# Routing weights of six stored expert pairs: copied by DMA instead of spread by a TensorE product

## What was changed

For stored pairs 6 to 11 the spread product of TensorE is left out. SyncE's queue loads the two rows of weights of pair q from the scratch, each repeated over 64 partitions, into the room of the kept up product of pair q - 5, once GpSimd's product of that pair has read it. Each pair takes two transfers, placed in the queue behind the loads of pairs 15, 17, 20, 23, 27 and 29. VectorE's product of such a pair now reads both operands from SBUF and writes the same PSUM bank as before.

```diff
-SPREADS_BEHIND = {9: (1,), 10: (2,), 11: (3,), 12: (4,), 13: (5,), 16: (6,), 18: (7,), 20: (8,), 23: (9,), 26: (10,), 30: (11,)}
+SPREADS_BEHIND = {9: (1,), 10: (2,), 11: (3,), 12: (4,), 13: (5,)}
+TURNED_UP_TO = 5
+STORED_SPREADS = {15: 6, 17: 7, 20: 8, 23: 9, 27: 10, 29: 11}
...
+        def stored_spread(q):
+
+            return up_of(q - TURNED_UP_TO)
...
+            def load_stored_spread(q):
+                sp.wait_ge(*gated_done(q - TURNED_UP_TO))
+                for k in range(2):
+                    sp.dma_start(stored_spread(q)[k * F:(k + 1) * F, :], w_scratch[2 * (q - 1) + k:2 * (q - 1) + k + 1, :].to_broadcast([F, HALF])).then_inc(sem[f"stored_in{q}"], 16)
+
             for q in range(STORED + 1, PAIRS + 1):
                 load_spread(q)
+                if q in STORED_SPREADS:
+                    load_stored_spread(STORED_SPREADS[q])
                 if q in LOADS_BEHIND:
                     load_group(RAW + LOADS_BEHIND.index(q))
...
                     ve.wait_ge(*gated_done(q))
-                    ve.wait_ge(sem["spread_ps"], q)
-                    v.tensor_tensor(hidden_of(q), gated_slot(q), hidden_of(q), ALU.mult).then_inc(sem["hid_sb"], 1)
+                    if q > TURNED_UP_TO:
+                        ve.wait_ge(sem[f"stored_in{q}"], 32)
+                        ve.wait_ge(*rest_done(q - 1))
+                        v.tensor_tensor(hidden_of(q), gated_slot(q), stored_spread(q), ALU.mult).then_inc(sem["hid_sb"], 1)
+                    else:
+                        ve.wait_ge(sem["spread_ps"], q)
+                        v.tensor_tensor(hidden_of(q), gated_slot(q), hidden_of(q), ALU.mult).then_inc(sem["hid_sb"], 1)
```

More of the change, by code:

```diff
@@ L231, in block_kernel @@
             sem[f"w_in{k}"] = ctx.enter_context(nc.semaphore(f"w_in{k}"))
+        for q in range(TURNED_UP_TO + 1, STORED + 1):
+            sem[f"stored_in{q}"] = ctx.enter_context(nc.semaphore(f"stored_in{q}"))
         for k in range(SPREADS):
```

## The computation

```
tidx, tw = _gate(x, gate_w, gate_bias)          # 8 of 64 experts for each token
w_dense = zeros((T, 64)).at[arange(T)[:, None], tidx].add(tw)

def body(acc, ws):
    wg, wu, wdn, cw = ws
    hmid = silu(x @ wg) * (x @ wu)
    return acc + cw[:, None] * (hmid @ wdn)
...
y = y + silu(x @ Ws_gate) * (x @ Ws_up) @ Ws_down
x = layernorm(x + y)
```

## The kernel as it stood

| what | value |
|---|---|
| time, median of 3 runs | 114.44 us (114.4 to 114.75) |
| the profiled execution: its own time, its span | 114.6 us, 112.5 us |
| spans of the 8 cores | 111.0 to 112.5 us |
| granted TensorE clock of the cores | 0.993 to 1.0 |
| busy: PE, DVE, ACT, POOL | 104.6 (93%), 84.6 (75%), 76.1 (68%), 66.1 (59%) us |
| the chain that ended last, by engine | PE 74%, DVE 17%, DMA 3%, issue 2%, ACT 1%, POOL 1% |
| window 56 to 65 us: PE, DVE, ACT, POOL busy; DMA share | 9.00, 7.66, 6.43, 8.64 of 9 us; 0.89 |
| window 70.5 to 76 us | 5.50, 4.70, 4.22, 5.07 of 5.5 us; 0.44 |
| window 83 to 90 us | 7.00, 5.57, 5.24, 4.99 of 7 us; 0.59 |
| `w_spread` transfers | 42 of 128 KB, 3.6 us from issue to landing |

### Its profile

One profiled execution on the slowest core, in us unless ns is written; L12 is line 12 of the kernel. 1 busy time (PEld: TensorE's weight loads), 2 busy tenths in 40 slices (PEclk: granted clock), 3 DMA queues, 4 the chain that ended last, 5 costly groups with the idle time before them and its releaser, 6 DMA issues.

```text
span 112.5 us, 1743 instructions; the slowest of 8 cores (111.0 to 112.5 us)
## 1 busy us (share of the span) xinstructions
PE 104.6 (93%) x532; PEld 84.8 (75%) x532; DVE 84.6 (75%) x224; ACT 76.1 (68%) x138; POOL 66.1 (59%) x52
## 2 busy tenths in 40 slices
PE   5897999999989999899999999999999999999940
PEld 2595889998749688676888888888888888888840
DVE  1267789765799988949689779797695977779661
ACT  5058699981447998396879478593937955747581
POOL 0042994036994000599999994984978637966000
PEclk9999999999999999999999999999999999999998
DMA  3999999800000000002488997167626635000002
GB/s 80 212 244 306 288 319 346 277 9 3 0 3 0 0 6 0 0 0 47 145 200 160 250 269 186 57 170 208 179 50 224 152 98 157 30 0 0 3 0 93
DMA packets 6617, 13.42 MB, mean 119 GB/s; under 512 B 1040, under 2 KB 1424, under 8 KB 6608
## 3 DMA queue, kind: packets, MB, share of 16 engines
q1 hardware_dynamic: 6608, 13.31, 43.1%
HBM read 12.91 MB, written 0.39 MB: 118 GB/s over the span
## 4 chain that ended last, share of the span: by engine, by line
PE 74%; DVE 17%; DMA 3%; issue 2%; ACT 1%; POOL 1%; DVEq 0%
PE ps L254 20%; PE ps L255 19%; PE ps L256 19%; PE ps L495 3%; DMA first<-first_in 3%; PE ps L665 2%; PE ps L505 2%; DVE hi L1052 1%; DVE sig L1039 1%; DVE biased L1044 1%; PE ps L506 1%; PE ps L426 1%; DVE replaced L1091 1%; PE ps L438 1%; DVE lo L1060 1%
## 5 line engine op out<-in xcount | busy, mean ns | idle before, releaser
L1173 DVE TENSOR_TENSOR hid_lo<-ps,hid_hi 128x512 fp32r<-128x512 f32 (+1 forms) x32 | 21.6, 690 | 9.9 <-ACT hid_hi L697 9.2
L697 ACT ACTIVATE hid_hi<-ps 128x512 fp32r<-128x512 f32 (+2 forms) x36 | 20.7, 585 | 9.6 <-DVE ps L1161 3.0
L256 PE MATMUL ps<-x1T_hi,w_lo 128*128 128x512 f32 (+1 forms) x70 | 26.3, 375 | 0.0
L896 POOL TENSOR_TENSOR act_g<-act_g,w_spread 128x512 f32<-128x512 f32 x15 | 19.4, 1297 | 9.3 <-ACT act_g L784 7.7
L850 POOL TENSOR_TENSOR w_lo<-w_raw,shared_room 128x768 fp32r<-128x768 f32 x12 | 22.2, 1855 | 0.0
L784 ACT ACTIVATE act_g<-ps 128x512 f32<-128x512 f32 x24 | 14.3, 598 | 8.0 <-PE ps L256 7.8
L254 PE MATMUL ps<-x1T_hi,shared_room 128*128 128x512 f32 (+1 forms) x50 | 19.4, 388 | 0.0
L255 PE MATMUL ps<-x1T_lo,shared_room 128*128 128x512 f32 (+1 forms) x50 | 19.3, 386 | 0.0
L891 POOL TENSOR_TENSOR gated<-gated 128x512 f32<-128x512 f32 x7 | 9.0, 1309 | 11.4 <-DVE w_tok L1108 11.4
L256 PEld LDWEIGHTS ps<-x1T_hi,w_lo 128*128 128x128 f32 x70 | 13.1, 188 | 2.6
L256 PE MATMUL ps<-hid_hi,w_lo 128*128 128x512 f32 x31 | 12.2, 394 | 0.0
(11 more groups left out here) (194 smaller groups left out, 228.9 us busy)
## 6 DMA issues: line engine op xcount, KB each, us to landing
w_raw<-w_pairs SPq DMA_DIRECT2D x16, 384.0 KB, 10.8
w_spread<-w_scratch SPq DMA_DIRECT2D x42, 128.0 KB, 3.6
x_tok<-x SPq DMA_DIRECT2D x2, 256.0 KB, 4.0
then<-then_in SPq DMA_DIRECT2D x1, 384.0 KB, 5.9
out<-x_tok SPq DMA_DIRECT2D x2, 128.0 KB, 1.7
first<-first_in SPq DMA_DIRECT2D x1, 194.0 KB, 3.5
w_scratch<-w_rows SPq DMA_DIRECT2D x1, 128.0 KB, 2.3
```

The costliest lines, as they stand in the source:

```text
L256: return nc.tensor.matmul(to, lhs[1], rhs[0], start=False, stop=stop)
L697: return nc.scalar.activation(to, of, ACT.Copy, **more)
L896: nc.gpsimd.tensor_tensor(silu_of(q), silu_of(q), w_spread[:, spread_slot(q), :], ALU.mult).then_inc(sem["weighted_sb"], 1)
L1173: v.tensor_tensor(hid_lo[units(q), hid_slot(q), :], hidden_of(q), hid_hi[units(q), hid_slot(q), :].bitcast(F32), ALU.subtract).then_inc(se ...
```

## A guess before measuring

TensorE was taken to bound the kernel where the change acts; from 114.44 us, five spreads' 1.17 us were counted on, little of the sixth, and most load delay was expected to vanish: 113.2 us, range 112.8 to 114.2.

## Measured

Slower: a run takes 2.5% more time than it did.

The changed kernel takes 117.34 us (median of 4 runs, 117.33 to 117.45) against 114.47 us before: a ratio of 1.0248, with an interval of 1.023 to 1.0266. It is slower by 2.9 us where 113.2 us was predicted. The profiled execution took 117.33 us and its slowest core spans 115.5 us, at a mean granted clock of 0.989.

What follows compares the result with a forecast made beforehand.

Steps and rivals of the forecast that it cites:

- VectorE loses no work by the change: In the tail, where VectorE and TensorE run nearly level, VectorE's own work was taken as not reduced.
- VectorE's last work only 0.15 us ahead of TensorE's need: In the tail, VectorE's first of two last subtractions ends about 105.7 us; TensorE's last down products reading them start at 105.87.
- most of the delay of the weight loads: Loads behind the first two stored pairs issue up to 2.5 us later; most was expected to vanish before their use.
- A spread costs about 0.23 us of TensorE: Between 56 and 98 us TensorE is always busy; six spreads removed save 1.4 us, five of them 1.17 us.
- The way to the other side: Late loads of pairs 17 to 19 hold GpSimd back 2.5 us, VectorE follows: 115.5 us; slower by over 0.3%: 0.09.

## Review

### Why the prediction was wrong

**The main cause.** The change gave VectorE's six products two inputs in SBUF, and such a product waits until GpSimd's running operation is over. It then takes 1.67 us in the mean instead of 0.69, and the six add 5.9 us to an engine that TensorE's down products wait for. With one operand put back into PSUM and all else as changed, the kernel took 114.37 us instead of 117.34: 3.0 us, the whole of the slowdown (the two were timed apart, and the kernel before took 114.44 and 114.47 us beside them). With that operand alone moved into SBUF in the kernel before, the median span of a core rose from 111.9 to 115.3 us. Where GpSimd was in no operation, the same product with two SBUF inputs took 0.69 us.

The Trainium skill states this rule: "SBUF — State Buffer", section "Who interferes with whom", says that an instruction of VectorE with two SBUF inputs contends with one of GpSimd that reads SBUF. In its section "Summary: rules for kernel authors" the same page of the Trainium skill says that the second one to issue is blocked fully until the first is done. The traces agree: on the slowest core all six products ended 0.55 to 0.57 us after GpSimd's operation did, and behind four of them GpSimd's next operation, being second, took about 1.75 us instead of 1.30.

**The step that failed.** The prediction said that VectorE loses no work by the change, and took its time as unchanged. It looked at which engine computes what, and so left the price of the product at 0.69 us, though the diff exchanges a PSUM operand for an SBUF one and GpSimd was busy for 29.31 of the 44 us from 65 to 109 us, in which the six products stand. They measured 1.67 us each. The prediction had itself found VectorE's last work only 0.15 us ahead of TensorE's need; 5.9 us more could not all stay hidden, and about half of it (3.0 us) reached the end.

**A second step that failed.** The prediction expected most of the delay of the weight loads to vanish in slack. That held only while TensorE kept its spreads: twelve transfers added to the kernel before left the median span at 111.7 us, beside 111.9. Once the spreads were gone, the transfers took back 0.7 to 1.5 us by median spans: with one operand in PSUM the kernel took 114.37 us with the transfers and 113.11 us without, with overlapping intervals. On the slowest core GpSimd waited 4.6 us for loads, VectorE 1.8 us for GpSimd, and TensorE's weight loads 3.1 us for VectorE, where they waited 0.6 us without the transfers. So even without the two SBUF operands the change would have gained nothing that was measured (ratio 0.9979, 0.9941 to 1.0018).

**What held.** A spread costs about 0.23 us of TensorE, and 1.2 to 1.4 us were expected from leaving six out. Left out with nothing in their place they gave a ratio of 0.9891, that is 1.25 us of 114.44 (0.5 to 2.0 by the interval).

**The way to the other side** that the prediction named was the late loads, at 115.5 us. They do act, by about 1 us, but they are the smaller part, and with them alone (one operand in PSUM) the time was 114.37 us. The larger part was not among the ways considered.

**What stays open.** The size of what the transfers take back is known only as 0.7 to 1.5 us, and that it comes from TensorE asking earlier is read from the waits alone. Whether the transfers could be placed in the queue so that they cost nothing, and whether the products could be placed where GpSimd is idle, was not tried.

### What to carry to other kernels

Before an operand is moved from PSUM to SBUF, look at what else VectorE's instruction reads: if both inputs then lie in SBUF and GpSimd is working at that time, count as its length what is left of GpSimd's running operation and most of the product's own length (here 0.56 of 0.69 us), not the product's length alone. An operand in PSUM can be worth a TensorE product that puts it there: here 0.23 us of TensorE saved 0.98 us of VectorE. And slack found in a trace is slack against the engine's pace in that trace; when the change itself speeds up the waiting engine, part of it may be gone, as 0.7 to 1.5 us of it seem to be here.

### What the runs showed of the hardware

The wait of VectorE behind GpSimd is shown as busy time, not as idle time: on the slowest core the six products have 0.0 us of idle ahead of them in the groups by line, and VectorE's share of the span rose from 75% to 78% although it did no more work. What gives it away is a longer mean (1666 ns beside 686) and a wide spread between equal instructions, 1267 to 1875 ns in the changed kernel, where the products with a PSUM operand took 684 to 695. Here equal instructions of varying length were waiting for something that no list of waits names, and the ends of GpSimd's operations, each 0.55 to 0.57 us ahead of theirs, told for what.
